# A two-attention, two-expert-pass layer on one core: the joints between its stages rearranged

### What is the reference?

```python
x = x + attn_a(layernorm(x))   # chunked linear attention, 16 heads of 16
x = x + ffn(layernorm(x))      # router picks 2 of 8 experts a row, plus shared experts
x = x + attn_b(layernorm(x))   # causal softmax attention with rope-like factors, biases
x = x + ffn(layernorm(x))      # the same experts again

def ffn(x):
    probs = softmax(x @ gate_w.T)
    routing_weights, selected = top_k(probs, 2)
    routing_weights /= routing_weights.sum(-1, keepdims=True) + 1e-20
    out = silu(x @ shared_gate.T) * (x @ shared_up.T) @ shared_down.T
    y = silu(x @ expert_gate[e].T) * (x @ expert_up[e].T) @ expert_down[e].T   # each expert e
    return out + sum over the selected e of routing_weight * y
```

### What does the change do?

The write-back of batch 3's x (`spill(3)`) and the reload of batch 1 move from before the first expert pass into attention b of batch 0. The `y` of batch 0 comes in four transfers, each with its semaphore, and is combined and measured by halves. The bias product (`bvt` through `w_out`) is done before batch 0's transposes, not behind them. GpSimd's fills in `before_b` wait for the low parts of the last shared stage. At the end all four batches have a place for `y`, the order of loads is 0, 3, 1, 2, batch 3 is weighted on ACT and added on POOL, and batch 2 goes in halves. The two pieces of an expert's weights share one semaphore.

```diff
-        yg = at("yg", [P, 3, T, 2 * D], F32, W)
+        yg = at("yg", [P, 4, T, 2 * D], F32, W)
...
-            return 16 * (KD if is_gu(i) else 1)
+            return 16 * (KD + 1 if FIRST_EX <= i < FIRST_B else 1)
...
+            def y_of(b, place, t0, t1, semaphore):
+                src = ytd[(b * T + t0) * 2 * P:(b * T + t1) * 2 * P, :].rearrange("(t p j) d -> p t (j d)", p=P, j=2)
+                sp.dma_start(yg[:, place, t0:t1], src).then_inc(semaphore, 16)
...
-                spill(b)
-                src = x_in[b + 2] if b + 2 < B else xd[b - 2]
-                sp.dma_start(x_of(b), rows(src)).then_inc(l_x[b % 2], 16)
+                if b < B - 1:
+                    spill(b)
+                    src = x_in[b + 2] if b + 2 < B else xd[b - 2]
+                    sp.dma_start(x_of(b), rows(src)).then_inc(l_x[b % 2], 16)
             blocks_in(0)
-            y_of(0, 0, 2)
+            for t in range(T):
+                y_of(0, 2, t, t + 1, l_yt[t])
...
-                if 1 <= b < B - 1:
+                if b < B - 1:
                     spill(B + b - 1)
-                    sp.dma_start(x_of(b - 1), rows(xd[b + 1])).then_inc(l_x[(b - 1) % 2], 16)
+                    sp.dma_start(x_of(b + 1), rows(xd[b + 1])).then_inc(l_x[(b + 1) % 2], 16)
...
             blocks_in(1)
-            for b in range(B):
-                if b == 3:
-                    sp.wait_ge(s_cb, 8 * (B + 1))
-                y_of(1, b, b % 3)
-            for b in range(B):
-                sp.wait_ge(s_cb, 8 * (B + b + 1))
-                sp.dma_start(rows(out[b]), xr[:, b] if b < 2 else x_of(b)).then_inc(s_out, 16)
+            for t in range(T):
+                y_of(0, 0, t, t + 1, l_yt[t])
+            y_of(3, 3, 0, T, l_y3)
+            y_of(1, 1, 0, T, l_y1)
+            for h in range(2):
+                y_of(2, 2, 2 * h, 2 * h + 2, l_yh[h])
+            sp.wait_ge(s_cb, 8 * (B + 1))
+            sp.dma_start(rows(out[0]), xr[:, 0]).then_inc(s_out, 16)
+            sp.wait_ge(s_cb, 8 * (B + 2))
+            sp.dma_start(rows(out[1]), xr[:, 1]).then_inc(s_out, 16)
+            sp.wait_ge(s_cp, 2 * T)
+            sp.dma_start(rows(out[3]), x_of(3)).then_inc(s_out, 16)
+            for h in range(2):
+                sp.wait_ge(s_cb, 8 * (B + 2) + 4 * h + 4)
+                sp.dma_start(rows(out[2])[:, 2 * h:2 * h + 2], x_of(2)[:, 2 * h:2 * h + 2]).then_inc(s_out, 16)
...
             def before_b():
                 pool.wait_ge(s_op, 2 * B)
+                pool.wait_ge(s_lo, 2 * ln_s(B - 1) + 2)
...
             results_out(1)
+            for i in range(2 * T):
+                pool.wait_ge(s_gy, 8 * (B - 1) + i + 1)
+                if i % 2:
+                    pool.wait_ge(s_cp, i)
+                nc.gpsimd.tensor_tensor(x_of(3)[:, i // 2, :], x_of(3)[:, i // 2, :], yg[:, 3, i // 2, i % 2 * D:(i % 2 + 1) * D],
+                                        ALU.add).then_inc(s_cp, 1)
...
             experts(1)
+            act.wait_ge(l_y3, 16)
+            for i in range(2 * T):
+                part = yg[:, 3, i // 2, i % 2 * D:(i % 2 + 1) * D]
+                nc.scalar.activation(part, part, ACT.Copy, scale=gwk[:, 3, i % 2, i // 2:i // 2 + 1]).then_inc(s_gy, 1)
...
+            def combined(b, x, place, tiles, done):
+                for pick in range(2):
+                    if pick:
+                        dve.wait_ge(s_cb, done + len(tiles))
+                    for t in tiles:
+                        nc.vector.scalar_tensor_tensor(x[:, t, :], yg[:, place, t, pick * D:(pick + 1) * D],
+                                                       gwk[:, b, pick, t:t + 1], x[:, t, :], ALU.mult, ALU.add).then_inc(s_cb, 1)
...
             experts(0)
-            for pick in range(2):
-                combined(0, 0, pick)
-            dve.wait_ge(s_cb, 8)
+            dve.wait_ge(s_bvw, 1)
+            nc.vector.tensor_copy(bvt, bank[:, 5, 0:D]).then_inc(s_rowb, 1)
+            dve.wait_ge(s_bvw, 2)
+            nc.vector.tensor_tensor(rowb[:, 1, :], rowb[:, 1, :], bank[:, 5, D:2 * D], ALU.add).then_inc(s_rowb, 1)
+            dve.wait_ge(l_x[0], 48)
             for h in range(2):
+                for t in (2 * h, 2 * h + 1):
+                    dve.wait_ge(l_yt[t], 16)
+                combined(0, x_of(0), 2, (2 * h, 2 * h + 1), 4 * h)
+                dve.wait_ge(s_cb, 4 * h + 4)
                 statistics(ln_b(0), h, x_of(0))
...
             experts(1)
-            for b in range(B):
-                for pick in range(2):
-                    combined(1, b, pick)
+            dve.wait_ge(l_xr, 32)
+            for t in range(T):
+                dve.wait_ge(l_yt[t], 32)
+                combined(0, xr[:, 0], 0, (t,), 8 * B + 2 * t)
+            dve.wait_ge(l_y1, 16)
+            combined(1, xr[:, 1], 1, tuple(range(T)), 8 * (B + 1))
+            for h in range(2):
+                dve.wait_ge(l_yh[h], 16)
+                combined(2, x_of(2), 2, (2 * h, 2 * h + 1), 8 * (B + 2) + 4 * h)
...
             experts(0)
-            unread(4, 55)
-            turned_in(ln_b(0))
             pe.wait_ge(w_lo, NPC)
             pe.wait_ge(l_rowb, 16)
             for k in range(KD):
-                ins = nc.tensor.matmul(bank[:, 6, k * P:(k + 1) * P], rowb[:, 0, k * P:(k + 1) * P], ident,
+                ins = nc.tensor.matmul(bank[:, 5, k * P:(k + 1) * P], rowb[:, 0, k * P:(k + 1) * P], ident,
...
+            unread(4, 2)
             pe.wait_ge(s_rowb, 1)
...
             ins.then_inc(s_bvw, 1)
+            unread(4, 28)
+            turned_in(ln_b(0))
```

More of the change, by code:

```diff
@@ L348, in build @@
         l_x = [sem(f"l_x{i}") for i in range(2)]
-        l_pc = [sem(f"l_pc{i}") for i in range(NPC)]
+        l_pc = [sem(f"l_pc{i}") for i in range(FIRST_EX)]
+        l_ex = [sem(f"l_ex{e}") for e in range(E)]
+        l_pc += [l_ex[e] for e in range(E) for _ in range(2)]
+        l_pc += [sem(f"l_pc{i}") for i in range(FIRST_B, NPC)]
         l_sp = sem("l_sp")
@@ L355, in build @@
         l_ys = [sem(f"l_ys{i}") for i in range(NYS)]
-        l_yg = [sem(f"l_yg{i}") for i in range(3)]
+        l_yt = [sem(f"l_yt{t}") for t in range(T)]
+        l_yh = [sem(f"l_yh{h}") for h in range(2)]
+        l_y1 = sem("l_y1")
+        l_y2 = sem("l_y2")
+        l_y3 = sem("l_y3")
+        s_cp = sem("s_cp")
         l_xr = sem("l_xr")
@@ L513, in spill @@
                 sp.wait_ge(l_sp, 16 * (n + 1))
-            def y_of(f, b, place):
-                src = ytd[b * 2 * L:(b + 1) * 2 * L, :].rearrange("(t p j) d -> p t (j d)", p=P, j=2)
-                sp.dma_start(yg[:, place], src).then_inc(l_yg[place], 16)
+            def y_of(b, place, t0, t1, semaphore):
+                src = ytd[(b * T + t0) * 2 * P:(b * T + t1) * 2 * P, :].rearrange("(t p j) d -> p t (j d)", p=P, j=2)
+                sp.dma_start(yg[:, place, t0:t1], src).then_inc(semaphore, 16)
             def edges_stacked(i):
@@ L594, in _ @@
                     rows_stacked(b, tau)
-                if 1 <= b < B - 1:
+                if b < B - 1:
                     spill(B + b - 1)
-                    sp.dma_start(x_of(b - 1), rows(xd[b + 1])).then_inc(l_x[(b - 1) % 2], 16)
+                    sp.dma_start(x_of(b + 1), rows(xd[b + 1])).then_inc(l_x[(b + 1) % 2], 16)
                 if b + 1 < B:
                     sp.wait_ge(s_cb, 8 * (b + 1))
-                    y_of(0, b + 1, 2)
+                    y_of(b + 1, 2, 0, T, l_y2)
                 for tau in range(4, NT):
@@ L606, in _ @@
             blocks_in(1)
-            for b in range(B):
-                if b == 3:
-                    sp.wait_ge(s_cb, 8 * (B + 1))
-                y_of(1, b, b % 3)
-            for b in range(B):
-                sp.wait_ge(s_cb, 8 * (B + b + 1))
-                sp.dma_start(rows(out[b]), xr[:, b] if b < 2 else x_of(b)).then_inc(s_out, 16)
-            sp.wait_ge(s_out, 16 * B)
+            for t in range(T):
[13 more added lines that the diff above has]
+                sp.dma_start(rows(out[2])[:, 2 * h:2 * h + 2], x_of(2)[:, 2 * h:2 * h + 2]).then_inc(s_out, 16)
+            sp.wait_ge(s_out, 16 * (B + 1))
         @block.gpsimd
@@ L912, in weighted @@
                 def weighted(b, i):
-                    act.wait_ge(l_yg[2], 16 * (b + 1))
+                    act.wait_ge(l_y2, 16 * b)
                     for t in (2 * i % T, 2 * i % T + 1):
@@ L1484, in _ @@
             split_lo(ln_b(0))
[L1485 to L1488, removed]
             for b in range(B):
@@ L2009, in _ @@
             for k in range(KD):
-                ins = nc.tensor.matmul(bank[:, 6, k * P:(k + 1) * P], rowb[:, 0, k * P:(k + 1) * P], ident,
+                ins = nc.tensor.matmul(bank[:, 5, k * P:(k + 1) * P], rowb[:, 0, k * P:(k + 1) * P], ident,
                                        start=True, stop=True, is_transpose=True)
             ins.then_inc(s_bvw, 1)
+            unread(4, 2)
             pe.wait_ge(s_rowb, 1)
             for n, (k, c) in enumerate((k, c) for k in range(KD) for c in range(2)):
```

(4 more changed lines are left out.)

### Where does the old version spend its time?

How to read it: one execution, slowest core, us unless ns; L and a number is a source line. 1 busy time by engine, 2 the same in 40 slices (tenths; PEclk the granted TensorE clock), 3 DMA queues, 4 the chain that set the end, 5 groups by cost and what they waited for, 6 DMA issues and landing times.

```text
span 939.1 us, 16984 instructions
## 1 busy us (share of the span) xinstructions
PE 823.7 (88%) x5737; PEld 599.6 (64%) x5737; DVE 586.7 (62%) x1742; ACT 374.7 (40%) x852; POOL 303.0 (32%) x365
## 2 busy tenths in 40 slices
PE   6979979979968899998989998899899988799980
PEld 5858858758846688956445744574457445588970
DVE  5657757657655465635775677478647773655545
ACT  3315315315213355522463436344624452255540
POOL 2140543144153133420342334234513321334440
PEclk9999999999998999998799979999989799899995
DMA  9999202003101333332410441035103210333328
GB/s 273 284 284 266 71 1 85 8 2 97 52 1 46 119 114 113 109 102 48 118 38 1 119 151 46 2 115 169 33 1 113 68 46 1 113 109 114 114 80 274
DMA packets 61324, 91.59 MB, mean 98 GB/s; under 512 B 7992, under 2 KB 45880, under 8 KB 61240
## 3 DMA queue, kind: packets, MB, share of 16 engines
q1 hardware_dynamic: 54040, 71.23, 26.6%
q0 software_dynamic: 6816, 18.75, 6.2%
q10 hardware_dynamic: 384, 0.52, 0.2%
HBM read 36.60 MB, written 41.29 MB: 83 GB/s over the span
## 4 chain that ended last, share of the span: by engine, by line
PE 55%; DVE 15%; issue 10%; ACT 8%; POOL 7%; DMA 4%; SPq 0%; POOLq 0%; DVEq 0%; ACTq 0%
PE bank L1517 11%; PE bank L1935 4%; PE bank L1752 4%; PE bank L1703 4%; POOL ytd L663 4%; PE bank L1860 3%; PE bank L1537 3%; PE bank L1772 3%; PE bank L1565 3%; PE bank L1915 3%; PE bank L1602 3%; POOL sc L647 2%; PE bank L1820 2%; DVE st L979 2%; DMA big<-ks 1%
## 5 line engine op out<-in xcount | busy, mean ns | idle before, releaser
L663 POOL DMA_INDIRECT ytd<-ys,ydest x78 | 74.7, 958 | 135.7 <-ACT ys L866 132.6
L635 POOL DMA_INDIRECT xsd<-xf,sidx x64 | 64.7, 1011 | 114.7 <-DVE sidx L1098 77.4
L1537 PE MATMUL bank<-ident 128*128 128x512 bf16 x391 | 98.6, 394 | 0.0
L1752 PE MATMUL bank<-w_ex,xT 128*128 x468 | 95.8, 340 | 3.1 <-DVE xT L1320 0.8
L1752 PEld LDWEIGHTS bank<-w_ex,xT 128*128 128x128 f32 x468 | 74.0, 190 | 9.3 <-issue 8.1
L1772 PE MATMUL bank<-w_ex,hT 88*128 x468 | 75.7, 297 | 2.6 <-ACT hT L859 2.2
L1517 PE MATMUL bank<-xt,w_sg 128*128 128x512 f32 x288 | 73.7, 405 | 4.6 <-ACT xt L748 4.6
L647 POOL TENSOR_TENSOR sc<-ve,cst 128x16 f32<-128x16 f32 x16 | 46.4, 2902 | 94.9 <-DVE ve L1224 93.6
L1772 PEld LDWEIGHTS bank<-w_ex,hT 88*128 88x128 f32 x468 | 60.4, 189 | 11.1 <-issue 9.1
L1517 PEld LDWEIGHTS bank<-xt,w_sg 128*128 128x128 f32 x288 | 53.0, 191 | 19.9 <-ACT xt L748 5.6
L623 POOL TENSOR_TENSOR rstd<-vl,cst 128x2 f32<-128x2 f32 x32 | 24.3, 759 | 121.7 <-DVE vl L984 121.7
(11 more groups left out here) (219 smaller groups left out, 1837.6 us busy)
## 6 DMA issues: line engine op xcount, KB each, us to landing
xsd<-rowb SPq DMA_DIRECT2D x3, 5590.0 KB, 47.1
xg<-xsd SPq DMA_DIRECT2D x78, 130.0 KB, 2.2
yg<-ytd SPq DMA_DIRECT2D x8, 1024.0 KB, 6.2
big<-edge SPq DMA_DIRECT2D x32, 128.0 KB, 2.7
big<-xt SPq DMA_DIRECT2D x64, 64.0 KB, 2.1
big<-ks SPq DMA_DIRECT2D x56, 64.0 KB, 2.1
xd<-xb SPq DMA_DIRECT2D x6, 512.0 KB, 3.1
ex_raw<-in_gu_t SPq DMA_DIRECT2D x16, 176.0 KB, 7.0
```

What stands on the lines that cost most here:

```text
L635: pool.indirect_dma_start(xsd, bass.IndirectOffsetOnAxis(sidx[:, n % 2, j, t:t + 1], 0), xf[:, t, :], None).then_inc(l_sc, 16)
L663: pool.indirect_dma_start(ytd, bass.IndirectOffsetOnAxis(ydest[:, j:j + 1], 0), ys[:, j % NYS, :], None).then_inc(l_ys[j % NYS], 16)
L1537: nc.tensor.matmul(bank[:, o, :], ident16[:, :], ident16[:, None, :].broadcast_to([P, 4, P]), start=True, stop=True, skip_group_check=True)
L1752: ins = nc.tensor.matmul(bank[:, 2 + j % 2, 0:2 * I], xT[:, j % 2, a, k, :], w_ex[:, bass.ds(w + (c * KD + k) * 2 * I, 2 * I)], start=(n = ...
```

### How long did it take before?

| what | value |
|---|---|
| median of 3 runs | 934.26 us (930.96 to 937.43) |
| profiled execution: its own time, its span | 940.8 us, 939.1 us |
| mean granted PE clock | 0.949 of full speed |
| PE busy | 823.7 us (88%) |
| DVE busy | 586.7 us (62%) |
| POOL busy | 303.0 us (32%) |
| clock granted in 410 to 433 us (into attention b) | 0.80 |
| DMA share and rate in 914 to 939.2 us (the end) | 0.77, 258 GB/s |
| the pair of normalizations (L993) at 276.06 us | 0.73 us |

### What was predicted before the run?

TensorE is busy or filled with dummy products nearly throughout, but all engines wait at four joints. Savings there sum to 14.5 us, giving 919.8; 1 us is taken back for a cooler TensorE and the moved write-back: 921 us, range 913 to 929.

### Did it help?

Change in run time: -1.0%.

The changed kernel takes 924.06 us (median of 18 runs, 921.52 to 930.3) against 934.38 us for the kernel before (18 runs, 930.11 to 944.95): a ratio of 0.9897, 95% interval 0.9877 to 0.9917, or 10.3 us less by the medians. The ratios here are taken over fast runs alone and so are not quite those of the medians. The profiled execution took 925.18 us, with a span of 923.4 us. The two profiled spans differ by 15.7 us, more than the medians; for most of the rest, the third batch of attention b took 4.8 us less and the fourth 1.0 us more than before, where nothing was changed, and over the eight profiled executions of this study such a batch takes 89.5 to 95.6 us. So the joints are measured here by stretches of the trace, each from one event to another close by.

What follows compares the result with a forecast made beforehand.

Steps and rivals of the forecast that it cites:

- four joints: Four places where all engines wait for one thing; time taken off those chains should come off the span almost whole, 14.5 us.
- GpSimd's fills moved out of the normalizations: Last shared stage: fills start after the last low part, so the second pair of normalizations no longer takes 3.02 us; 2.2 us saved.
- expert rows loaded ahead of the write-back: Entry to the experts: first rows no longer stand behind batch 3's write-back and its wait, 2.92 us plus issue; 2.9 us saved.
- bias product moved into the wait for y: Joint into the second attention: projection could begin at 427.37 but began at 432.83, after the bias product; 5.3 us saved.
- y of batch 0 in four transfers: Same joint: four transfers replace one of 5.38 us, the first half combined and measured while the second arrives; 1.7 us saved.
- the last combination on three engines: End: VectorE does 24 combinations, not 32 (eight are 3.3 us); less its waits, with the last output half as large, 2.4 us.
- the way to a worse end: Strongest way to not faster: GpSimd's end additions slow VectorE, TensorE's clock falls, write-back delays stacked rows; 14 us back, 934.

### Why the prediction came out close, and which step of it failed

The forecast was 921 us, faster, from a sum of 14.5 us over four joints less 1 us; measured are 924.06 us, 10.3 us less than before (ratio 0.9897, 0.9877 to 0.9917). The gain comes from two stretches of the chain of waits that became shorter. From the first inverse deviation of the last shared stage to the first expert product it was 42.3 us and is 35.8 to 37.0, where GpSimd's fills and the write-back were moved away: 5.3 to 6.5 us less, where 2.2 and 2.9 were forecast. From the experts' last scatter to the second projection of attention b it was 26.5 us and is 20.2 to 22.0, where the bias product was moved and y comes in parts: 4.5 to 6.3 us less, where 5.3 and 1.7 were forecast. The end, forecast to give 2.4 us, lost about 2. That error alone is larger than the 3 us by which the forecast missed, so the nearness of 921 is in part luck.

Each part by itself, from the kernel with that part alone put back, but for y of batch 0, which is read from the traces before and after:

| joint | predicted | measured |
|---|---|---|
| GpSimd's fills moved out of the normalizations | 2.2 us | 3.8 to 5.0 us |
| expert rows loaded ahead of the write-back | 2.9 us | 3.1 to 4.3 us |
| bias product moved into the wait for y | 5.3 us | 1.9 to 3.8 us |
| y of batch 0 in four transfers | 1.7 us | 1.3 to 1.7 us |
| the last combination on three engines | 2.4 us | -1.7 to -2.5 us |

The first two rows add to 6.9 to 9.3 us, more than the 5.3 to 6.5 that the two gave together, so these measured parts are not to be summed: with the fills still in their old place, moving the write-back took only 42.3 - 40.8 = 1.5 us off this stretch, and with the write-back in its old place, moving the fills took 42.3 - 40.1 = 2.2. The clock differs between these single executions, and how much of this is the clock stays open.

- **The fills.** Beside GpSimd's fills the second pair of VectorE's normalizations took 3.02 us, without them 0.73. In the trace before, the fill ran 277.00 to 278.89, and the transposes that needed the first of that pair began at 279.09. The Trainium skill's page SBUF — State Buffer, section "Who interferes with whom", says that VectorE in a two-port mode, which `tensor_scalar` can enter, shares a pair of ports to on-chip memory with GpSimd, and that whichever of the two issues first keeps the other out for its whole length; the trace agrees, as the fill began 0.06 us ahead of that pair. The prediction had this wait, but not what followed: TensorE idled in that wait, and the products behind it then ran at a lower clock (4.33 us before at a granted clock of 0.67, and 4.99 us at 0.56 with only the fills put back, against 3.31 us at 1.00).
- **The row loads.** With only the write-back put ahead again, its 2.92 us stood on the chain of waits, and the first expert product came 3.1 to 4.3 us later. Moving it into attention b cost nothing visible there: from the experts' last scatter to the shared stage of attention b's first batch it was 94.6 us without it, 89.9 to 93.3 with it.
- **The bias product.** The sum took its whole duration, 3.78 us, and the copy ahead of it: 5.3 us, where the two times that it named lie 5.46 apart. That duration was a matter of the clock: it ran at 0.50 of full speed (1.2 GHz), just after TensorE had waited for the normalizations, while the same product in the wait for y took 1.99 us in five of six executions (granted clock 1.00 in the one with the old end) and 3.21 us at 0.55 in the sixth. So a slow stretch stayed at the joint and fell on the first projection: 5.32 us at a clock of 0.52 in the changed kernel, and 3.99 to 5.44 us in the six, against 3.10 us at 0.99 with only the product put back. The projection starts 4.7 us sooner, and what is left behind it is 1.9 to 3.8 us; in whole runs the product put back alone costs 3.8 us (927.83 against 924.06).
- **The four transfers.** The last normalizations of batch 0 start 12.84 us behind the last scatter's issue, 14.58 before, and 12.84 to 13.3 in the seven executions with the four transfers. Here the estimate of 1.7 us held, or was a little high; no run put the one transfer back by itself.
- **The end is the step that failed.** It was written as "VectorE does 24 combinations in place of 32 ... so eight are 3.3 us", less the waits. It held that fewer combinations end sooner. VectorE's combinations were not what was short: with batch 3's megabyte loaded first, batch 1 landed 13.4 us behind the last scatter and VectorE idled 4.15 us. Then GpSimd's additions, which read and write the same memory, slowed it from 3.38 to 5.59 us for eight, and it finished 22.45 us behind the scatter in place of 21.1, with outputs still to write, for 3.85 us in place of 3.4. The last output, half as large, was no help: it landed 3.4 us behind its issue, where the whole one before took 2.9. With the old end alone put back this stretch is 24.6 us, with the new one 26.3 to 26.95. Without GpSimd's additions the eight took 3.38 us again; loading batch 1 first took the wait down to 1.96 us, but the additions then fell on batch 2 (6.42 in place of 3.50 us) and the output of batch 3 came last: 26.9 us in all.

The additions' slowing of VectorE stood in the prediction as part of the way to a worse end, and was left out of its sum. The same section of the Trainium skill says that a VectorE instruction with two inputs in on-chip memory contends with a GpSimd instruction that reads it; the trace agrees, 884 ns (median) in place of 480 for one combination. The Trainium skill's page DMA: Bandwidth & Descriptors, section "Two DMAs through the same engine are not ordered", says that within one queue of one DMA engine descriptors start in order; the trace agrees in that batch 1's y moved from 13.4 to 11.2 us behind the scatter when it was issued ahead of batch 3's.

Not tried: four places for y with the combinations on VectorE alone in the order of arrival. Open is also why the fills or the write-back put back cost 7 us in the medians (931.16 and 930.84 us), and 3 to 5 us at their joints: the intervals, 3 us to either side, allow both, and a batch of attention b varies by up to 6 us between executions.

### What carries over to other kernels?

At a joint that everything waits for, look for what stands on the chain without need: a write-back ahead of the loads, a product of constants behind the data, a fill on GpSimd beside the VectorE work in the chain; put back alone, these cost 2 to 5 us each here. Count a product moved out of a stretch at the low clock at its time at full clock: here 1.99 us and not 3.78, since what came first there in its place ran slowly instead. Before work is split over more engines at the end, check that the engine relieved is not waiting for transfers, and that the helper's own work does not slow it: here eight combinations less for VectorE made the end 2 us longer.

### What did the runs show of the hardware that was not expected?

Eight additions on GpSimd (128x256 each, 722 ns) took 2.2 us from eight combinations of VectorE beside them in one order of loads, and 2.9 us (6.42 against 3.50) in the other. A megabyte of y in four transfers had its first half in use 3.4 us after the first issue (410.38 - 406.95), while in one transfer it took 5.38 us to land; at the end, the transfers queued behind others took 8.65 us (batch 1) to 10.2 us (the last half of batch 2) from issue to landing.
